# A state-space and mixture-of-experts kernel: the sum over states on GpSimd in two halves, the second behind the next step's scans

## What was changed

The addition of L561 is made half by half. Between the halves GpSimd waits for `s_scan` to reach `2 * i + 4`, that is until VectorE has ended both scans of step i + 1; the last state of each chunk (n = 15) has no such wait. `s_y` is counted up by the second half alone. Nothing else moves, so whatever follows the sum in GpSimd's program stands behind the wait too: low parts of weights (L573), `h1l` (L566) and the next step's `hidden_low`. The first two steps of chunk 1 were summed half by half elsewhere, and stay as they were.

```diff
                     if i < NS * NC - 1:
-                        G.tensor_tensor(y[:], y[:], ring[:, PLACE[sc][n], :, :], ALU.add).then_inc(s_y, 1)
+                        G.tensor_tensor(y[:, 0, :], y[:, 0, :], ring[:, PLACE[sc][n], 0, :], ALU.add)
+                        if n < NS - 1:
+
+                            g.wait_ge(s_scan, 2 * i + 4)
+                        G.tensor_tensor(y[:, 1, :], y[:, 1, :], ring[:, PLACE[sc][n], 1, :], ALU.add).then_inc(s_y, 1)
```

## The computation

```python
# per batch row: T = 1024, d = 256 channels, n = 16 states
def step(h, inp):                       # scanned over the tokens
    xt, dtt, Bt, Ct = inp
    dA = jnp.exp(dtt[:, :, None] * A)
    h = h * dA + (dtt * xt)[:, :, None] * Bt[:, None, :]
    y = jnp.einsum('bdn,bn->bd', h, Ct) + xt * D
    return (h, y)
...
x = x + ga * mamba(layernorm(x) * (1 + ca) + sa)
x = x + gb * ffn(layernorm(x) * (1 + cb) + sb)   # gelu branch, 6 experts (top 2), expm rotations
```

## The kernel as it stood

| what | value |
| --- | --- |
| time, median of 3 runs | 520.52 us (520.0 to 523.82) |
| span of the profiled execution, slowest core (cores 510.2 to 517.3) | 517.3 us |
| busy: TensorE, VectorE, ScalarE, GpSimd | 372.2, 398.2, 244.5, 230.4 us |
| steps of chunk 0, 60 to 222 us: VectorE, GpSimd, TensorE busy | 159.99, 81.65, 92.64 of 162 us |
| chunk 1, 222 to 300 us: VectorE, GpSimd, TensorE busy | 76.56, 46.83, 61.24 of 78 us |
| chunk 1, 300 to 365 us: VectorE, GpSimd, TensorE busy | 61.84, 36.85, 52.61 of 65 us |
| after the steps, 365 to 517 us: VectorE, TensorE busy | 69.11, 130.44 of 152 us |
| a scan, shortest and median: chunk 0; chunk 1 | 1191 and 1217 ns; 1259 and 2002 ns |
| product with C (L1484), mean of 32 | 1218 ns |
| operation making `u` (L1458), mean of 64 | 679 ns |

### Profiler output for the unedited kernel

One profiled execution on the slowest core, in us unless ns is written; L12 is line 12 of the kernel. 1 busy time (PEld: TensorE's weight loads), 2 busy tenths in 40 slices (PEclk: granted clock), 3 DMA queues, 4 the chain that ended last, 5 costly groups with the idle time before them and its releaser, 6 DMA issues.

```text
span 517.3 us, 5634 instructions; the slowest of 8 cores (510.2 to 517.3 us)
## 1 busy us (share of the span) xinstructions
PE 372.2 (72%) x1896; PEld 240.8 (47%) x1896; DVE 398.2 (77%) x537; ACT 244.5 (47%) x395; POOL 230.4 (45%) x176
## 2 busy tenths in 40 slices
PE   0959473446476567277497969886785879999995
PEld 0735252334355326256243724545453648475673
DVE  2347999999999999999999997999778253223335
ACT  1435831463575278432628556462330482817342
POOL 2005353662647545448469355384527334203023
PEclk9978686668976779599759987998898899999999
DMA  6872202202211200020000000000000001000001
GB/s 167 236 147 40 85 0 81 81 3 80 64 58 42 81 1 0 1 82 0 0 1 0 2 1 0 1 1 0 1 1 1 0 2 42 0 2 1 0 1 41
DMA packets 22904, 17.46 MB, mean 34 GB/s; under 512 B 9686, under 2 KB 20060, under 8 KB 22876
## 3 DMA queue, kind: packets, MB, share of 16 engines
q1 hardware_dynamic: 20700, 15.01, 10.8%
q10 hardware_dynamic: 2176, 2.10, 1.5%
HBM read 16.05 MB, written 1.05 MB: 33 GB/s over the span
## 4 chain that ended last, share of the span: by engine, by line
PE 23%; DVE 22%; issue 10%; ACT 2%; POOL 0%; DVEq 0%; ACTq 0%; POOLq 0%
PE hp L754 9%; PE ep L773 7%; DVE ring L1472 6%; PE ep L777 3%; DVE u L1458 2%; DVE st_b L1115 1%; ACT hid L1025 1%; DVE ring L1484 1%; DVE hid L1348 1%; PE misc L677 1%; DVE dtx L1324 1%; DVE na L1365 1%; DVE y L1336 1%; PE misc L731 1%; PE bcp L798 1%
## 5 line engine op out<-in xcount | busy, mean ns | idle before, releaser
L561 POOL TENSOR_TENSOR y<-y,ring 128x1024 f32<-128x1024 f32 x29 | 73.0, 2516 | 102.6 <-DVE ring L1484 102.6
L497 POOL TENSOR_TENSOR hid<-full,hid 128x512 f16<-128x512 f32 x40 | 53.3, 1342 | 81.1 <-ACT hid L1025 81.0
L1024 ACT ACTIVATE full<-hp,b 128x512 f32<-128x512 f32 x64 | 44.0, 688 | 91.7 <-PE hp L754 77.9
L653 PE MATMUL bcp<-bcs,sel 128*128 128x512 bf16 x64 | 28.0, 454 | 44.7 <-DVE u L1458 27.1
L1472 DVE TENSOR_TENSOR_SCAN ring<-ring,state,u 128x512 f32<-128x512 f32 x32 | 58.1, 1819 | 0.0
L773 PE MATMUL ep<-weh,hid 128*128 128x256 f16 x192 | 47.2, 284 | 11.4 <-DVE na L1365 11.4
L1472 DVE TENSOR_TENSOR_SCAN ring<-ring,u 128x512 f32<-128x512 f32 x32 | 50.5, 1618 | 0.0
L1348 DVE TENSOR_TENSOR hid<-full,hid 128x512 f16<-128x512 f32 x24 | 21.1, 879 | 36.0 <-ACT hid L1025 36.0
L773 PE MATMUL ep<-wel,hid 128*128 128x256 f16 x192 | 47.2, 283 | 0.0
L1365 DVE SCALAR_TENSOR_TENSOR na<-ep,wE,na 128x256 f32<-128x256 f32 x48 | 22.5, 478 | 31.4 <-PE ep L777 31.4
L754 PE MATMUL hp<-xnh,w1h 128*128 128x512 f16 x128 | 41.4, 408 | 5.8 <-ACT hid L1025 5.2
(11 more groups left out here) (255 smaller groups left out, 817.5 us busy)
## 6 DMA issues: line engine op xcount, KB each, us to landing
xr<-in_L_ffn_ew_dram SPq DMA_DIRECT2D x12, 512.0 KB, 3.6
xr<-in_L_ffn_aw_dram SPq DMA_DIRECT2D x4, 512.0 KB, 7.2
xin<-in_L_attn_x_dram SPq DMA_DIRECT2D x2, 512.0 KB, 5.2
ring<-in_L_wmod_dram SPq DMA_DIRECT2D x1, 1024.0 KB, 11.5
xr<-in_L_attn_x_dram SPq DMA_DIRECT2D x2, 512.0 KB, 4.2
out_dram<-ring SPq DMA_DIRECT2D x8, 128.0 KB, 1.7
hid<-in_L_ffn_gens_dram ACTq DMA_DIRECT2D x2, 256.0 KB, 5.3
hid<-in_gens_t_dram ACTq DMA_DIRECT2D x2, 256.0 KB, 7.1
```

What stands on the lines that cost most here:

```text
L497: G.tensor_tensor(hidl[:, h // ME % 2, h % ME, :], full[:, h % FULL, :], hidh[:, h // ME % 2, h % ME, :], ALU.subtract).then_inc(s_hlo_p, 1)
L561: G.tensor_tensor(y[:], y[:], ring[:, PLACE[sc][n], :, :], ALU.add).then_inc(s_y, 1)
L653: M(bcp[i % 3][:], sel[:, j * NS + n:j * NS + n + 1].to_broadcast([P, P]), bcs[:, c, :], start=True, stop=True).then_inc(s_bb, 1)
L1024: A(full[:, h % FULL, :], hp[h % 2][:], ACT.Gelu, bias=b1[:, h:h + 1], scale=1.0 / WS)
```

## On the chip

The edit saved 4.8% of the run time.

The kernel with the change takes 497.22 us (median of 4 runs, 495.66 to 499.36) against 521.44 us before (4 runs); the ratio is 0.952, with a 95% interval of 0.947 to 0.958. The profiled execution took 496.99 us, its slowest core 494.9 us.

The account below looks back on a forecast made before the run. VectorE was taken to bound the steps; 520.5 us less 17 (12 in chunk 0, 5 in chunk 1) gave 503.5, raised to 506 for new waits. Range 496 to 518 us in 8 cases of 10.

Parts of the forecast that it names:

- VectorE is the bound: Steps of both chunks: VectorE busy 160 of 162 us in chunk 0, 138 of 143 us in chunk 1.
- the product with C, with one input in PSUM, isn't held up: Next step's product: reads PSUM and lasts 1.22 us, so half of each sum can be moved beside it.
- the held half must run beside the product and not behind it: Each held step: half of the sum, about 1.2 us of 2.36, moves beside the next product with C.
- a held step gives back up to 1.2 us: 15 steps of chunk 0 and 13 of chunk 1: each can return up to 1.2 us of VectorE's time.
- the 12 us forecast for chunk 0: Chunk 0: two thirds of 15 held steps at 1.2 us, as low parts of weights still collide; 12 us.
- GpSimd's low parts only as something that still collides: Chunk 0: low parts of weights still follow and collide, so only two thirds of 15 x 1.2 us counted.
- the sum fall on the exponentials' work in chunk 0: Chunk 0: the sum falls on the exponentials' work, 2.72 us for an operation taking 0.69 elsewhere.
- the scans lost nearer 30 us than 32: All 64 scans: 108.6 us together against 77 at the shortest's 1.2 us, so some 32 us lost.
- The term that missed: the split: GpSimd's sum in each held step: the first half passes beside `u`; no gain counted for splitting itself.
- The term that was too small: chunk 1: Chunk 1: a third of 13 held steps at 1.2 us, as VectorE sometimes already waits for TensorE; 5 us.
- The 2.5 us set aside for new waits: Whole kernel: some of the gain turns into new waits, so 503.5 us was raised to 506.
- The rival: 28 steps: work behind GpSimd's held half comes late, VectorE stalls a microsecond more than it gains; about 527 us; slower chance 0.12.

Follow-up runs that it names:

- a fill: Kernel before, with the sum of L561 replaced by a GpSimd memset of y to zeros for 29 of the 32 states: 488.73 us in one run.

## Review

### Why the prediction was right, and which of its terms were wrong

**The main cause.** VectorE bounds the steps (busy 146.8 of 148.7 us in chunk 0 before), and a scan, or another of its operations with two inputs in SBUF, is held up while a GpSimd operation that reads SBUF, begun before it, is under way. The product with C and the making of `u` (the input `dtx` times B), with one input in PSUM, aren't. The change moves half of each sum beside the product. A step of chunk 0 in which GpSimd has only the sum to do (from the product of state 11 to that of state 12, on core 0) isolates this: it took 6.09 us before and 5.01 with the change. With the sum in two halves but no wait it took 6.03, with the half held one operation longer, until the product had ended, 6.02, and with the whole sum in its old place and the wait behind it 6.15. With the whole sum held until the next scans had ended, so that it ran beside the product and `u`, it took 4.91, and with the sum cut to 4 columns 4.90.

In the whole kernel the change gave 24 us, and the sum cut to 4 columns 40 (481.2 us instead of 521). The change has two parts that are worth measuring apart. Held as a whole until the next scans had ended, the sum gave a ratio of 0.970, about 16 us; made in two halves without the wait, 0.981, about 10 us; both together, 0.952. VectorE's busy time on core 0 for the same 537 instructions fell by 27.9 us, 12.8 of them in the scans.

Operations with two inputs in SBUF are not the only ones held up. In the kernel before, the copy of the last states, 128x2, takes 0.17 us as a rule and 1.91 beside a low part of weights:

```profile
71.43 1.91 DVE L1480 COPY state<-ring 128x2 f32<-128x2 f32 x1
...
70.27 3.04 POOL L573 TENSOR_TENSOR w1l<-xr,w1h 128x1024 f16<-128x1024 f32 x1
```

**What the prediction had right.** That VectorE is the bound: the stages of the steps gave 23.8 us, the rest nothing. That the product with C, with one input in PSUM, isn't held up: on core 0 it took 1.20 to 1.22 us and an operation making `u` 0.65 to 0.69, each time, in the kernels with the whole and with the halved sum, held or not. That the held half must run beside the product and not behind it: with the half held until the product had ended the kernel took 527.6 us, and chunk 0 lost all but what the split gives. That a held step gives back up to 1.2 us: the isolated step above gave 1.08.

That the 12 us forecast for chunk 0 (two thirds of 15 steps at 1.2 us) met 12.7 is in part luck. The gain isn't spread like that: on core 0 nine of the 15 steps from product to product gained 1.0 to 4.1 us, 17.0 together, three lost 4.2 us together, and three stayed within 0.1. The prediction also had GpSimd's low parts only as something that still collides. They are held too, and holding them gains: with the whole sum in its old place and only the work behind it held until the next scans had ended, chunk 0 was 8.9 us shorter.

Two smaller readings were off. The forecast had the sum fall on the exponentials' work in chunk 0 and on scans only in chunk 1; in the later steps of chunk 0 before it held up scans too, 3.52 us for two that take 2.33 undisturbed. And the scans lost nearer 30 us than 32, as the shortest of chunk 1 takes 1.26 us and not 1.2.

The Trainium skill, "SBUF — State Buffer", section "Who interferes with whom", says that a VectorE instruction with two SBUF inputs contends with GpSimd instructions that read SBUF and not with those that only write it, that one with at most one SBUF input (outside the 2-port modes) doesn't, and that whichever starts first blocks the other for its whole length. The traces agree: 1.22 us for the product beside a half sum, 2.42 us for a scan behind a whole one, 0.69 us for a two-input operation beside a fill, and with the halves alone 2.19 us for a half sum that a scan had beaten by 0.21 us.

**The term that missed: the split.** The prediction counted only what was moved beside the product, and let the first half pass beside `u` as half of a sum that was otherwise unchanged. The split does two things of its own. It can let VectorE in between two GpSimd operations: with the halves alone a scan that began 0.21 us before the second half took 1.34 us. And, as far as the runs tell, what waits behind a shorter held part comes less late: with the whole sum held, VectorE was idle in chunk 1 for 17.9 us, mostly waiting for ScalarE and TensorE, and with half of it for 7.4 us. It also shortened the gap between the chunks from 10.4 to 8.4 us, for which the prediction had no term: the two operations there that make `dtx`, with both inputs in SBUF, took 5.38 us beside an undivided sum and a low part of weights, and 3.43 us beside halves.

**The term that was too small: chunk 1.** It was put at 5 us (a third of 13 steps at 1.2 us), because VectorE already waited there for TensorE. It gave 9.1. VectorE got rid of 12.1 us of busy time (134.7 to 122.6), and only 3.0 us of it turned into waiting (4.4 to 7.4 us idle). The 2.5 us set aside for new waits beyond that didn't come, apart from 1.4 us after the steps. So 506 us was 9 us too high, mainly by 4 from chunk 1, 2 from the gap and 2.5 from that reserve.

**The rival.** The way to the slow side was that what GpSimd has behind the held half comes late. The mechanism is real, as the 17.9 us of idle time with the whole sum held show, and with the half held until the product had ended it outweighed the gain: 25.5 us idle and 1.3% slower. With the half beside the product, as in the change, VectorE's idle time in chunk 1 rose by 3 us.

**What stays open.** How far the 40 us could be had: with the sum cut the kernel is 16 us faster than with the change, in which the first half takes 1678 ns instead of the 1270 that an undisturbed one needs. No run here took the low parts away from GpSimd or made them shorter.

### What to carry to other kernels

Look for which VectorE operations take both inputs from SBUF and which read PSUM, and time GpSimd's operations to start with the latter; a wait that is off by one operation can lose the whole gain (497 against 528 us here). Try a long GpSimd operation in pieces about as long as that window: here two halves alone gave 1.9%, as the end of a piece can give VectorE a turn, and holding one half instead of the whole left VectorE 10 us less idle in chunk 1. An engine at 45% busy may still cost 40 us, as GpSimd's sum did here, when the engine that sets the time stands still for it, so the question is what its operations run beside, and not how long they are.

### What the runs showed that was not expected

The ratios of the two parts multiply to that of the whole (0.981 x 0.970 = 0.951, measured 0.952, each known to about 0.01), but the stages of core 0 don't add up so evenly. In chunk 0 the wait alone gains 13.5 us, more than both together with 12.7, and the split alone 4.5; in chunk 1 each alone gains 4.4 to 5.4 and both together 9.1.

It need not be the sum that fills the product's time. From the product of state 1 to that of state 11 in chunk 0 core 0 took 107.8 us before, 102.2 with the change, and 101.5 with the whole sum in its old place and only GpSimd's later work held until the next scans had ended. The change is ahead of that kernel by 1.1 us in each of four other steps of chunk 0, one of them the isolated step above.

TensorE's mean granted clock in chunk 1 rose from 0.88 to 0.95 of 2.4 GHz with the change (a mix of the two levels, 1.2 and 2.4 GHz), while its busy share stayed at 79% (109.75 of 139.1 us, 102.06 of 130.0). In chunk 0, ahead of it, it had been busy for 60% in both, at 0.73 and 0.80. With the sum cut to 4 columns chunk 1 had 0.96. How much of chunk 1's gain comes from that no run separates.
